# Weights of a recurrent layer stack loaded over GpSimd's queue instead of SyncE's

### What does this kernel compute?

```python
h1 = leaky_relu(layer_norm(x1 @ W1.T))      # W1: 256 x 5120
h2 = leaky_relu(layer_norm(x2 @ W1.T))
h1 = leaky_relu(layer_norm(h1 @ W2.T))      # W2: 64 x 256
h2 = leaky_relu(layer_norm(h2 @ W2.T))
h = jnp.concatenate([h1, h2], axis=-1)
h = leaky_relu(layer_norm(h @ W3.T))        # W3: 8 x 128
return h @ W4.T                             # W4: 1 x 8
```

### What does the change do?

GpSimd's list gets the loads of W of all units but the first, in the same order and with the same waits for their buffers: those of the first group right after its constants, the two of the second group after its first two roots. SyncE's list keeps the first unit's W and all of x, w2, w3 and w4. The second part of the first unit's W gets a semaphore of its own, and the counts for the ring follow.

```diff
--- before.py
+++ after.py
@@ -224,6 +224,7 @@
             return acc[:, h3_bank[g][a], B * J + a * J * N3:B * J + b * J * N3]
 
         first_w_landed = sem("first_w_landed")
+        second_w_landed = sem("second_w_landed")
         first_x_landed = sem("first_x_landed")
         w_landed = [sem(f"w_landed{s}") for s in range(W_RING)]
         xs_landed = [sem(f"xs_landed{s}") for s in range(S_RING)]
@@ -276,7 +277,7 @@
             return half % E_RING, 16 * (half // E_RING + 1)
 
         def w_slot(u):
-            return W_AT[u.n] % W_RING, 16 * (W_AT[u.n] // W_RING + 1)
+            return W_AT[u.n] % W_RING, 16 * ((W_AT[u.n] - 1) // W_RING + 1)
 
         def x_half_of(g, pair, c):
             return x[g, pair].rearrange("(c p n) -> c p n", c=2, p=P)[c]
@@ -313,19 +314,6 @@
 
         @block.sync
         def _(sp):
-            def load_w(i):
-                if i >= len(W_WORK):
-                    return
-                u = W_WORK[i]
-                s, landed = w_slot(u)
-                if i >= W_RING:
-                    past = W_WORK[i - W_RING]
-                    if past.kind == "S":
-                        sp.wait_ge(w_mid_ready, W_SEVENS[past.n] + 1)
-                    else:
-                        sp.wait_ge(w_lo_ready, w_pieces(past))
-                sp.dma_start(w_raw[:, s, :], w1[u.pair]).then_inc(w_landed[s], 16)
-
             def load_seven(nth):
                 if nth >= len(SEVENS):
                     return
@@ -347,33 +335,21 @@
             def load_halves(u, k):
                 load_half(u.parts[k].half + E_RING)
 
-            def load_w_after(u):
-                if u.g == 0 and u.n + W_RING < len(FIRST):
-                    load_w(u.n + W_RING)
-
             pair = UNITS[0].pair
             first_half = x_half_of(0, pair, 0)
             sp.dma_start(w_raw[:, 0, 0:N1], w1[pair, :, 0:N1]).then_inc(first_w_landed, 16)
             sp.dma_start(xe_raw[:, 0, 0:NC], first_half[:, 0:NC]).then_inc(first_x_landed, 16)
-            sp.dma_start(w_raw[:, 0, N1:], w1[pair, :, N1:]).then_inc(w_landed[0], 16)
+            sp.dma_start(w_raw[:, 0, N1:], w1[pair, :, N1:]).then_inc(second_w_landed, 16)
             sp.dma_start(xe_raw[:, 0, NC:], first_half[:, NC:]).then_inc(xe_landed[0], 16)
             load_half(1)
-            load_w(1)
             load_half(2)
-            load_w(2)
             load_half(3)
             load_seven(0)
-            load_w_after(UNITS[0])
             load_halves(UNITS[0], 1)
             load_halves(UNITS[0], 2)
             load_seven(1)
-            load_w_after(UNITS[1])
             for es, n, after in RUNS:
-                if n:
-                    load_w_after(n)
                 for j, u in enumerate(es[1:], 1):
-                    if j > 1:
-                        load_w_after(u)
                     for k in range(len(u.parts)):
                         load_halves(u, k)
                         if n and j == 1 and k == 0 and not crosses(es):
@@ -390,10 +365,6 @@
                     sp.dma_start(w3_sb[:], w3).then_inc(small_landed, 16)
                     sp.dma_start(w4_sb[:], w4.rearrange("(o t) n -> o t n", o=1).broadcast_to([P, B * T, N3]))\
                         .then_inc(small_landed, 16)
-                if n and n.n + 8 == W_WORK[len(FIRST)].n:
-                    sp.wait_ge(h3_summed, B)
-                    for i in range(len(FIRST), len(W_WORK)):
-                        load_w(i)
             sp.wait_ge(y_ready, GROUPS + 1)
             sp.dma_start(out, y[:]).then_inc(y_stored, 16)
             sp.wait_ge(y_stored, 16)
@@ -408,6 +379,17 @@
                 pool.wait_ge(consts_ready, 3 + h)
                 pool.memset(half_ones[h * N2:(h + 1) * N2, h:h + 1], 1.0).then_inc(consts_ready, 1)
 
+            def load_w(i):
+                u = W_WORK[i]
+                s, landed = w_slot(u)
+                if i >= W_RING:
+                    past = W_WORK[i - W_RING]
+                    if past.kind == "S":
+                        pool.wait_ge(w_mid_ready, W_SEVENS[past.n] + 1)
+                    else:
+                        pool.wait_ge(w_lo_ready, w_pieces(past))
+                pool.dma_start(w_raw[:, s, :], w1[u.pair]).then_inc(w_landed[s], 16)
+
             def root12(n, a, b):
                 pool.wait_ge(var12_ready, n)
                 pool.tensor_tensor(inv12[:, a * J:b * J], var12[:, a * J:b * J], minus_half[:, a * J:b * J], ALU.pow)\
@@ -418,9 +400,14 @@
                 pool.tensor_tensor(inv3[:, a * T:b * T], var3[:, a * T:b * T], minus_half[:, a * T:b * T], ALU.pow)\
                     .then_inc(inv3_ready, 1)
 
+            for i in range(1, len(FIRST)):
+                load_w(i)
             pool.wait_ge(consts_ready, 5)
             root12(1, 0, B)
             root3(1, 0, B)
+            pool.wait_ge(h3_summed, B)
+            for i in range(len(FIRST), len(W_WORK)):
+                load_w(i)
             root12(2, 0, 1)
             root12(3, 1, 2)
             root3(2, 0, 1)
@@ -511,7 +498,7 @@
             mean(u, 0)
             centre(u, 0, w_half_of_eight(w_his, u.pair, 0)).then_inc(w_hi_ready, 1)
             hi(u, u.parts[0])
-            act.wait_ge(w_landed[0], 16)
+            act.wait_ge(second_w_landed, 16)
             mean(u, 1)
             centre(u, 1, w_half_of_eight(w_his, u.pair, 1)).then_inc(w_hi_ready, 1)
             hi(u, u.parts[1])
```

### What does the profiler show before the change?

One profiled execution on the slowest core, in us unless ns is written; L12 is line 12 of the kernel. 1 busy time (PEld: TensorE's weight loads), 2 busy tenths in 40 slices (PEclk: granted clock), 3 DMA queues, 4 the chain that ended last, 5 costly groups with the idle time before them and its releaser, 6 DMA issues.

```text
span 240.2 us, 2896 instructions
## 1 busy us (share of the span) xinstructions
PE 229.5 (96%) x1022; PEld 184.9 (77%) x1022; DVE 195.6 (81%) x250; ACT 152.2 (63%) x239; POOL 8.3 (3%) x16
## 2 busy tenths in 40 slices
PE   7987999999999999989999999999999999999982
PEld 2865888888888788868778887888888888888762
DVE  1779989889799999795669499999988999676234
ACT  6869799595994968683666426646546767242620
POOL 1000000000000000000000410000000000000023
PEclk9997999999999999999999999999999999999985
DMA  5999967687778687528524436588685504310000
GB/s 189 405 416 406 326 198 271 241 293 235 236 266 294 179 266 252 199 86 316 197 87 151 164 124 216 190 297 285 202 289 189 175 14 161 103 72 4 0 0 1
DMA packets 13550, 47.99 MB, mean 200 GB/s; under 512 B 1888, under 2 KB 2272, under 8 KB 11744
## 3 DMA queue, kind: packets, MB, share of 16 engines
q1 hardware_dynamic: 13536, 47.81, 57.5%
HBM read 47.80 MB, written 0.00 MB: 199 GB/s over the span
## 4 chain that ended last, share of the span: by engine, by line
PE 75%; DVE 11%; ACT 7%; issue 2%; DMA 2%; POOL 1%; SPq 1%; POOLq 0%; DVEq 0%; ACTq 0%
PE acc L845 71%; DVE xe_lo L587 3%; ACT xe_hi L479 3%; PE acc L976 2%; DMA xe_raw<-x 2%; ACT unused L433 1%; PE acc L964 1%; ACT xt_hi L479 1%; DVE we_lo L604 1%; DVE x_sum L640 1%; DVE xt_lo L587 1%; DVE ws_lo L595 1%; DVE xr_lo L587 1%; PE acc L984 1%; DVE x_sum L645 1%
## 5 line engine op out<-in xcount | busy, mean ns | idle before, releaser
L479 ACT CAST xe_hi<-xe_raw 128x1024 fp32r<-128x1024 f32 (+1 forms) x49 | 50.2, 1027 | 33.5 <-PE acc L845 27.9
L587 DVE TENSOR_TENSOR xe_lo<-xe_raw,xe_hi 128x1024 fp32r<-128x1024 f32 (+1 forms) x49 | 58.0, 1198 | 15.5 <-ACT xe_hi L479 15.3
L845 PE MATMUL acc<-xe_lo,we_hi 128*128 128x512 f32 x176 | 68.9, 391 | 0.8 <-DVE xe_lo L587 0.8
L845 PE MATMUL acc<-xe_hi,we_lo 128*128 128x512 f32 x176 | 68.6, 390 | 0.0
L845 PE MATMUL acc<-xe_hi,we_hi 128*128 128x512 f32 x176 | 48.3, 391 | 0.3 <-PE acc L845 0.3
L845 PEld LDWEIGHTS acc<-xe_lo,we_hi 128*128 128x128 f32 x176 | 33.0, 188 | 8.8 <-issue 2.1
L845 PEld LDWEIGHTS acc<-xe_hi,we_hi 128*128 128x128 f32 x176 | 32.9, 188 | 7.4 <-issue 0.7
L845 PEld LDWEIGHTS acc<-xe_hi,we_lo 128*128 128x128 f32 x176 | 33.0, 188 | 6.8
L479 ACT CAST xt_hi<-x_sum 128x2048 fp32r<-128x2048 f32 x14 | 26.7, 1910 | 16.1 <-DVE x_sum L650 16.1
L587 DVE TENSOR_TENSOR xt_lo<-x_sum,xt_hi 128x2048 fp32r<-128x2048 f32 x14 | 32.0, 2286 | 1.9 <-ACT xt_hi L479 1.9
L479 ACT CAST xr_hi<-xs_raw 128x1536 fp32r<-128x1536 f32 x14 | 20.7, 1478 | 6.6 <-PE acc L845 6.2
(11 more groups left out here) (87 smaller groups left out, 263.2 us busy)
## 6 DMA issues: line engine op xcount, KB each, us to landing
xe_raw<-x SPq DMA_DIRECT2D x51, 512.0 KB, 4.3
xs_raw<-x SPq DMA_DIRECT2D x14, 1024.0 KB, 5.1
stage<-w SPq DMA_DIRECT2D x21, 256.0 KB, 4.8
xe_raw<-x SPq DMA_DIRECT2D x2, 256.0 KB, 3.6
stage<-w SPq DMA_DIRECT2D x2, 128.0 KB, 2.7
w_raw<-w SPq DMA_DIRECT2D x1, 64.0 KB, 3.8
w_sb<-w SPq DMA_DIRECT2D x1, 8.0 KB, 3.7
w_sb<-w SPq DMA_DIRECT2D x1, 16.0 KB, 3.9
```

The lines of the kernel that those rows point to most:

```text
L479: act.copy(hi_of(u, part), raw_of(u, part)).then_inc(hi_ready[part.buffer], 1)
L587: dve.tensor_tensor(lo_of(u, part), raw_of(u, part), hi_of(u, part).bitcast(F32), ALU.subtract)\
L845: return pe.matmul(acc[:, bank, :], w, x, start=first, stop=True, skip_group_check=True)
```

### What were the times without the change?

| | |
|---|---|
| time, median of 3 (lowest to highest) | 240.85 us (240.16 to 242.06) |
| the profiled execution: time, span | 241.95 us, 240.2 us |
| mean granted clock of TensorE | 0.976 |
| busy: PE, PEld | 229.5 us (96%), 184.9 us (77%) |
| busy: VectorE, ScalarE, GpSimd | 195.6 us (81%), 152.2 us (63%), 8.3 us (3%) |
| SyncE's list held for W buffers (after the low part of an E unit's W) | 19.6 us, 9 waits |
| SyncE's list held for halves of x | 111.8 us, 44 waits |
| ScalarE waiting for a load of W | 0.9 us, 1 wait |
| ScalarE waiting for halves of x | 5.5 us, 4 waits |
| loads of W of 256 KB | 21, median 4.8 us from issue to landing |

### What happened to the run time?

Slower: a run takes 0.86% more time than it did.

| | before | changed |
|---|---|---|
| median of 20 executions each (lowest to highest) | 240.42 us (239.98 to 242.06) | 242.45 us (241.55 to 244.75) |
| ratio to before, 95% interval | | 1.0086 (1.0063 to 1.0110) |
| the profiled execution: time, span, mean granted clock | 241.95, 240.2 us, 0.976 | 243.51, 241.7 us, 0.977 |
| busy: TensorE, VectorE, ScalarE, GpSimd | 229.5, 195.6, 152.2, 8.3 us | 229.6, 195.5, 152.2, 19.7 us |

The change costs 2.03 us by the medians. The busy times of the three computing engines are the same, so no work got slower; TensorE waits longer. Its mean granted clock is alike in the two profiled executions, but the stretches at the low clock lie in different places, which matters further down.

The account below looks back on a forecast made before the run. The prediction took the first whole half of x to bound the start and TensorE's matmuls the rest from 20.41 us; plus 0.9 us on 240.85 gave about 241.7 us, range 240.3 to 244.3 us.

Parts of the forecast that it names:

- nothing to win behind 20 us: From 20.41 us on: SyncE's waits for W buffers cost nothing; loads of x leave earlier, but no path engine waits.
- the border at 20.41 us: Before 20.41 us PE is fed late and the change acts; from there the chain is matmul after matmul.
- the path goes through the first loads: Before 20.41 us: the chain runs through x's first whole half, issued at 2.58 us; it lands 0.6 to 1.3 us later.
- the two W gain nothing by being early: Second and third unit's W: ScalarE needs them at 8.17 and 10.71 us and did not wait for either.
- the delay: Landing of x's first whole half: 0.6 to 1.3 us later if one to two W loads get in; sum plus 0.9 us.
- One for one: Start of the kernel: whatever delays the landing of x's first whole half delays the end by as much.
- The rival that was priced: Kernel start: GpSimd's slow first transfers land second W 3 us after 8.17 us; end near 244.5 us; chance of slower 0.24.

### Why was the prediction right on the place and the sign, and too small in the sum?

**The main cause.** The second and third unit's W, 256 KB each, used to stand behind the first whole half of x in SyncE's list. On a queue of their own they are issued at 1.6 us and share the transfer engines with the data that ScalarE waits for; this data was used 1.3 to 1.9 us later than before, and the end came later with it. With these two loads alone moved to GpSimd the kernel took 1.0073 times its time (1.0044 to 1.0103); with all the others moved and these two left in SyncE's list it took 1.0011 (0.9979 to 1.0044). The change as a whole measured 1.0086, 240.42 to 242.45 us.

**Right: nothing to win behind 20 us.** The prediction said that SyncE's waits for W buffers cost nothing, as no engine on the path waits for the x behind them. After the change these waits turned into longer waits for buffers of x (111.8 to 141.4 us), and the kernel with the other 19 loads moved and these two left took no less time than before (1.0011, 0.9979 to 1.0044). Two readings behind this step were too smooth. TensorE is not at nine tenths in every slice from the seventh to the last: the 18th has eight tenths and the last two eight and two, which changes nothing here. And the border at 20.41 us held for that one trace: with the two loads left in SyncE's list ScalarE and VectorE set the pace until 31.89 us.

**Right: the path goes through the first loads.** The forecast had the first whole half of x land later and the end with it. Its cast began at 9.13 us instead of 7.21.

**Right: the two W gain nothing by being early.** ScalarE used them without waiting before, at 8.17 and 10.71 us, and without waiting after, at 10.08 and 12.63 us.

**Too small: the delay.** The forecast put 0.6 to 1.3 us on that landing, for one to two loads of 256 KB at the 405 to 416 GB/s of the slices from 6 us on, and 0.9 us in the sum; 1.92 us was measured on the landing and 2.03 us in the time. Three things stand behind this, the last of them not shown. The first: not one to two loads got in, but both whole. They had landed at 6.8 and 8.0 us, ahead of the half at 9.1 us, and at 410 GB/s they make 1.3 us by themselves. Counted from the trace with the two loads back in SyncE's list, where the half is cast at 7.72 us, the delay is 1.31 us with these two alone on GpSimd and 1.41 us with the whole change; the trace of before, with its cast at 7.21 us, is the earlier of two with the same first loads. The second: it followed only the load that the chain named. Two loads ahead of it in SyncE's list, the second part of the first W and the second block of the first unit's x, had not landed either when GpSimd issued; they were used 1.34 and 1.86 us later, TensorE stood still for 1.95 us for want of that block, and the chain after the change runs through it. The third: the transfers meet before 6 us, where the rate is lower. In the stretches from 2 to 6 us the trace of before moved 212 and 347 GB/s:

```profile
2.00:4.00 2.00, 2.00 (x6) 0.76 (x5) 0.00 (x0) 1.02 (x4) 0.00 (x0) 1.00 0.82 212
4.00:6.00 2.00, 1.62 (x5) 0.53 (x3) 1.18 (x2) 1.46 (x6) 0.00 (x0) 1.00 0.94 347
```

and the changed kernel 234 and 251 (columns: stretch, us, busy us and count of PE, PEld, DVE, ACT, POOL, granted clock, share of the transfer engines, GB/s):

```profile
2.00:4.00 2.00, 2.00 (x6) 0.73 (x5) 0.00 (x0) 1.06 (x5) 0.87 (x2) 1.00 0.81 234
4.00:6.00 2.00, 2.00 (x7) 1.14 (x5) 1.18 (x2) 0.48 (x1) 0.00 (x0) 1.00 0.85 251
```

That is 1,118 KB (2 us of each rate) and 970 KB; the 148 KB that were moved less would make 0.36 us more. But this is not clear of the spread: the trace with the two W back in SyncE's list moved 124 KB more than that of before (237 and 384 GB/s) with the same first loads, and the trace with these two alone on GpSimd only 46 KB less (221 and 315 GB/s) and was nearly as late (cast at 9.03 us). With the 0.36 us the sum would be 1.6 us and leave 0.3 us of the 1.92 us open, less than the 0.5 us by which two executions with the same first loads differed.

**Luck in the time.** The forecast of 241.7 us stands 0.75 us below the measured 242.45 us, though its loss of 0.9 us is less than half of the measured one. It started from 240.85 us, the median of three, and twenty executions gave 240.42 us. The interval of the loss (0.63 to 1.10%) also reaches beyond the 1% within which the forecast put its chance of 0.70.

**One for one, but for the clock.** The prediction took it that what is lost at the landing is lost at the end. Against the trace of before the shift was 1.92 us at the cast of the half, 2.40 us when TensorE began on the low parts of the first S unit, and 1.80 us at the second S unit. Both steps go with the clock. In the changed kernel TensorE waited 1.95 us before 8.62 us, and the low clock came there:

```profile
8.00:10.00 2.00, 1.38 (x4) 0.89 (x5) 0.69 (x1) 1.34 (x2) 0.54 (x1) 0.73 1.03 422
10.00:12.00 2.00, 2.00 (x6) 1.56 (x5) 1.79 (x3) 2.00 (x8) 0.00 (x0) 0.50 1.03 432
...
20.00:22.00 2.00, 1.01 (x4) 0.48 (x3) 2.00 (x3) 2.00 (x2) 0.00 (x0) 1.00 0.72 287
22.00:24.00 2.00, 1.19 (x5) 1.01 (x6) 2.00 (x2) 2.00 (x8) 0.00 (x0) 1.00 0.53 131
```

At 0.50, the 1.2 GHz level, TensorE was so late that ScalarE's cast of the third whole half, at 14.71 us, waited 0.37 us for its buffer. In the trace of before TensorE waited 0.91 and 1.34 us around 18 to 20 us, and its clock was low from 20 to 24 us, where the changed kernel's was 1.00; so the trace of before fell behind there, and the shift shrank:

```profile
20.00:22.00 2.00, 1.58 (x4) 1.29 (x5) 2.00 (x2) 2.00 (x7) 0.00 (x0) 0.58 1.05 420
22.00:24.00 2.00, 2.00 (x7) 1.57 (x6) 2.00 (x4) 2.00 (x8) 0.00 (x0) 0.57 0.99 412
```

Between two traces whose granted clock was 1.00 up to 36 us the delay is carried on one for one: with the two loads alone on GpSimd, against both of them back in SyncE's list, it is 1.31 us at the cast, 1.31 us at the first S unit and 1.29 us at the second. Why the clock fell in one execution and not in another stays open: with the two loads back in SyncE's list TensorE waited the same 0.91 and 1.34 us, and the granted clock from 20 to 24 us was 1.00:

```profile
20.00:22.00 2.00, 1.08 (x5) 0.88 (x6) 2.00 (x2) 2.00 (x8) 0.00 (x0) 1.00 0.99 365
```

**The rival that was priced.** The strongest way to over 1% was that GpSimd makes its first transfers ready too slowly. It did not come: the two landed at 6.8 and 8.0 us and were used at 10.08 and 12.63 us. The danger lay at the other end, in their being early.

**Two queues, one set of transfer engines.** The second block of the first unit's x, issued by SyncE at 2.1 us, took 3.8 us from issue to landing before the change and 4.1 us with the two W back in SyncE's list. With a second queue beside it, it took 5.7 us in the changed kernel, 5.0 us with only these two loads on GpSimd and 4.8 us with the two issued by ScalarE. The Trainium skill, page "DMA: Bandwidth & Descriptors", section "Queues, rings and completion order", says that each transfer engine takes turns between the queues that have work for it, packet by packet; the traces agree in effect, by these landings. The Trainium skill, same page, section "Issuing engines are not separate DMA queues", says that issuing from several engines saves only the sequencer's time for issuing. Here it saved none on the path, and cost 2.03 us. No kernel was run in which GpSimd holds the two loads back until the first whole half has landed; that a second queue costs nothing if it starts later rests on the other 19 loads, which stayed on GpSimd at a ratio of 1.0011.

### To carry to other kernels

One queue filled by one engine is also an order of urgency. Moving loads that are needed later onto a second queue lets them overtake what stood ahead of them; at the start of a kernel, where every engine waits for the first few hundred KB, their bytes over the bandwidth of that stretch come straight onto the path, so follow each load that has not landed when the second queue starts, not only the one that the chain of waits names. And a list's long waits are no gain in store: look first whether anyone waits for what stands behind them.

### What did the runs show of the hardware?

- Issuing a load of W took GpSimd 536 ns (median of 21, 11.5 us in all), where SyncE needed 328 ns (median of 21); GpSimd had the time.
- From 2 to 6 us the trace with the two early loads on ScalarE's queue moved 312 and 347 GB/s (1,318 KB), those on GpSimd's queue 234 and 251 (970 KB). One trace each, and the run with neither moved 237 and 384 against 212 and 347 of before, so this is a hint and no finding.
- A granted clock of 1.00 need not mean matmuls at full pace. With only the two early loads on GpSimd, TensorE waited 1.29 us before 6.20 us, and its rows of single matmuls from 7.19 to 10.18 us show 0.63 us each, as they do from 9.91 us in the changed kernel at a granted clock of 0.50, where 0.39 us is usual; the granted clock of that trace is given as 1.00 from 6 to 12 us.
- The times of the changed kernel go with the granted clock: of its 20 executions the seven at a mean clock of 0.977 or less took 243.24 us or more, the thirteen at 0.985 or more 242.72 us or less.
